# Self-attention of a Perceiver block: projection ahead of the products with V, residual added by VectorE, fewer normalisation chains

## The diff under test

The diff (a unit is `(kind, group of four tiles, part)`; TN prepares transposed halves of the input, QK and VV make queries, keys and values, WT the gate weights, XT the input of the feed-forward part):

- TensorE does the projection of tile s-3 ahead of the products with V of tile s-2, where it came behind them.
- The residual x and the bias row are no longer added by two products into PSUM. GpSimd adds the projection's bias to x once for each four tiles (`RESIDUAL`), and VectorE adds the projection out of PSUM to that, where ScalarE copied it out. The bias row's own product moves from ahead of the loop into step 1.
- The units of preparation are spread otherwise, V's parts later. VectorE makes the low halves of a step's units in the step after, ahead of its sum; ScalarE and GpSimd do their parts earlier in the step.
- Four chains in place of six: the second normalisation of one group of tiles shares a chain with the first of the next. Tiles 8 to 12 are weighted with one GpSimd product and one VectorE addition in place of two VectorE instructions for each tile. The transposes of tiles 4 to 7 (`XT 1`) move behind the loop.
- Six more warming products stand in the setup, two low-half transposes of tiles 4 to 7 come earlier on VectorE, and one wait for the weights' low half is later.

```diff
-    0: [("TN", 2, 0), ("TN", 2, 1)], 1: [("QK", 2, 0), ("VV", 1, 0)], 2: [("QK", 2, 1), ("VV", 1, 1)], 3: [("QK", 2, 2)],
-    4: [("QK", 2, 3), ("TN", 3, 0), ("TN", 3, 1)], 5: [("QK", 3, 0)], 6: [("QK", 3, 1), ("VV", 2, 0)], 7: [("QK", 3, 2), ("VV", 2, 1)],
-    8: [("QK", 3, 3)], 9: [("WT", 0, 0), ("WT", 0, 1)], 10: [("VV", 3, 0), ("WT", 0, 2)], 11: [("VV", 3, 1), ("WT", 0, 3)],
-    16: [("XT", 0, 0), ("XT", 0, 1)], 17: [("XT", 1, 0), ("XT", 1, 1)],
+    0: [("TN", 2, 0), ("TN", 2, 1)], 1: [("QK", 2, 0)], 2: [("QK", 2, 1)], 3: [("QK", 2, 2), ("TN", 3, 0)],
+    4: [("QK", 2, 3), ("TN", 3, 1)], 5: [("VV", 1, 0), ("QK", 3, 0)], 6: [("QK", 3, 1), ("VV", 1, 1)], 7: [("QK", 3, 2), ("VV", 2, 0)],
+    8: [("QK", 3, 3)], 9: [("VV", 2, 1), ("WT", 0, 0)], 10: [("WT", 0, 1), ("WT", 0, 2)], 11: [("VV", 3, 0)], 12: [("WT", 0, 3)],
+    13: [("VV", 3, 1)], 17: [("XT", 0, 0), ("XT", 0, 1)],
 }
-ENDING = [("XT", 2, 0), ("XT", 2, 1), ("XT", 3, 0), ("XT", 3, 1)]
+ENDING = [("XT", 1, 0), ("XT", 1, 1), ("XT", 2, 0), ("XT", 2, 1), ("XT", 3, 0), ("XT", 3, 1)]
...
-NORMS = [(0, 8), (8, 13), (13, 16)]
+WARM = (12, 6)
+RESIDUAL = {2: 0, 4: 1, 6: 2, 9: 3}
+GROUPS = [(0, 8), (8, 13), (13, 16)]
+WEIGHTED = {13: (0, 4), 14: (4, 8), 17: (8, 13)}
 CHAIN = 12
-AGGREGATED = [8, 16, 21, 26, 29, 32]
 ROOT_GUESS = 1597463007.0
 MAXIMA = [(0, 4), (4, 8), (8, 13), (13, 16)]
+
+
+def column_of(t, again):
+
+    lo, hi = next(g for g in GROUPS if g[0] <= t < g[1])
+    return lo + t + (hi - lo) * again
+
+
+SPANS = [(0, 8), (8, 21), (21, 29), (29, 32)]
+CHAINED = [[(0, 0)], [(0, 1), (1, 0)], [(1, 1), (2, 0)], [(2, 1)]]
 
...
+        def project(t):
+
+            for g in range(KT):
+                last = pe.matmul(Y_PS[:, 0:D], OT[:, t % 2, g, :], WP[:, g, :], start=(g == 0), stop=(g == KT - 1))
+            return last
+
+        busy(WARM[0])
+        for at, x in enumerate(SETUP):
             setup(x)
-        pe.wait_ge(sm["in_wp"], 16)
-        pe.wait_ge(sm["bp_row"], 2)
-        for g in range(KT):
-            last = pe.matmul(Y_PS[:, 0:D], OT[:, 0, g, :], WP[:, g, :], start=(g == 0), stop=(g == KT - 1))
-        last.then_inc(sm["bp_ps"], 1)
+            if at == 1:
+                busy(WARM[1])
         scores(0)
         for s in range(STEPS):
             if live(s + 1):
                 scores(s + 1)
+            if s == 1:
+                pe.wait_ge(sm["in_wp"], 16)
+                pe.wait_ge(sm["bp_row"], 1)
+                project(0).then_inc(sm["bp_ps"], 1)
+            if live(s - 3):
+                t = s - 3
+                if t == 0:
+                    pe.wait_ge(sm["bp_row"], 2)
+                pe.wait_ge(sm["ot"], t + 1)
+                need(pe, sm["y_sb"], t)
+                project(t).then_inc(sm["y_ps"], 1)
             if live(s - 2):
                 t = s - 2
...
                         last = pe.matmul(O_PS[row:row + 32, col:col + SQ], V[:, t // 4 % 2, 2 * (t % 4) + w, j, :],
                                          PT[:, t % 2, j, w * SQ:(w + 1) * SQ], start=True, stop=True, skip_group_check=True)
                 last.then_inc(sm["pv"], 1)
-            if live(s - 3):
-                t = s - 3
-                if t == 0:
-                    pe.wait_ge(sm["bp_row"], 3)
-                pe.wait_ge(sm["ot"], t + 1)
-                need(pe, sm["y_sb"], t)
-                pe.matmul(Y_PS[:, 0:D], CST[:, C_ID:C_ID + P], XN[:, t, :], start=True, stop=False)
-                pe.matmul(Y_PS[:, 0:D], ONE[0:1, :], BP[0:1, :], start=False, stop=False)
-                for g in range(KT):
-                    last = pe.matmul(Y_PS[:, 0:D], OT[:, t % 2, g, :], WP[:, g, :], start=False, stop=(g == KT - 1))
-                last.then_inc(sm["y_ps"], 1)
             for x in BESIDE.get(s, []):
...
                 act.wait_ge(sm["t_sub"], s + 1)
                 nc.scalar.activation(T[:, s % 3], T[:, s % 3], ACT.Exp, scale=1 / 16).then_inc(sm["t_exp"], 1)
-            if live(s - 3):
-                t = s - 3
-                act.wait_ge(sm["y_ps"], t + 1)
-                nc.scalar.activation(XN[:, t, :], Y_PS[:, 0:D], ACT.Copy).then_inc(sm["y_sb"], 1)
...
+            if s == 16:
+                act.wait_ge(sm["chain"], 2 * CHAIN)
+                centred(range(8, 13))
                 normal_again(range(0, 4))
-            if s == 16:
+            if s == 17:
                 normal_again(range(4, 8))
-            for x in BESIDE.get(s, []):
-                setup(x)
-        act.wait_ge(sm["chain"], CHAIN * 4)
-        normal_again(range(8, 13))
         setup(ENDING[0])
         setup(ENDING[1])
-        act.wait_ge(sm["chain"], CHAIN * 6)
-        normal_again(range(13, 16))
+        act.wait_ge(sm["chain"], 3 * CHAIN)
+        normal_again(range(8, 13))
         setup(ENDING[2])
         setup(ENDING[3])
+        act.wait_ge(sm["chain"], 4 * CHAIN)
+        normal_again(range(13, 16))
+        setup(ENDING[4])
+        setup(ENDING[5])
 
...
+                pool.wait_ge(sm["wg_clip"], 2)
+                pool.tensor_tensor(blk, blk, wide[1], ALU.mult).then_inc(sm["wg_val"], 1)
+            if s in RESIDUAL:
+                r = RESIDUAL[s]
+                pool.wait_ge(sm["bp_row"], 2)
+                pool.wait_ge(sm["tr_ps"], 2 * r + 2)
+                pool.tensor_tensor(XN[:, 4 * r:4 * r + 4, :], XN[:, 4 * r:4 * r + 4, :], BP[:, :].unsqueeze(1).broadcast_to([P, 4, D]), ALU.add)\
+                    .then_inc(sm["xp"], 1)
+            if 10 <= s < 14:
+                t = 4 * (s - 10)
...
+            if s in WEIGHTED:
+                lo, hi = WEIGHTED[s]
+                pool.wait_ge(sm["xz"], hi)
+                pool.tensor_tensor(XN[:, lo:hi, :], XN[:, lo:hi, :], LG[:, :].unsqueeze(1).broadcast_to([P, hi - lo, D]), ALU.mult)\
                     .then_inc(sm["xg"], 1)
-            for x in BESIDE.get(s, []):
...
+            v, t, r = WE[:, span], WU[:, span], WR[:, span]
+            for group, again in CHAINED[g]:
+                for i in range(*GROUPS[group]):
+                    c = column_of(i, again)
+                    dve.bn_aggr(MW[:, c, :], STAT[:, i, :]).then_inc(sm["aggr"], 1)
+            dve.wait_ge(sm["aggr"], hi)
+            dve.tensor_scalar(v, MW[:, span, 1], LN_EPS, None, ALU.add).then_inc(sm["chain"], 1)
...
-            dve.wait_ge(sm["xb"], i + 1)
-            dve.tensor_tensor(X[:, lo:lo + 4, :], XN[:, lo:lo + 4, :], X[:, lo:lo + 4, :], ALU.add).then_inc(sm["x2"], 1)
+            dve.wait_ge(sm["xb"], (hi - 1) // 4 + 1)
+            dve.tensor_tensor(X[:, lo:hi, :], XN[:, lo:hi, :], X[:, lo:hi, :], ALU.add).then_inc(sm["x2"], 1)
             dve.wait_ge(sm["x2"], i + 1)
-            for t in range(lo, lo + 4):
+            for t in range(lo, hi):
...
+                setup(x)
             if live(s - 1):
                 t = s - 1
...
+            if s == 1:
+                dve.wait_ge(sm["bp_ps"], 1)
+                dve.tensor_tensor(BP[:, :], Y_PS[:, 0:D], BP[:, :], ALU.add).then_inc(sm["bp_row"], 1)
             if live(s - 3):
                 t = s - 3
+                dve.wait_ge(sm["y_ps"], t + 1)
+                if t % 4 == 0:
+                    dve.wait_ge(sm["xp"], t // 4 + 1)
+                dve.tensor_tensor(XN[:, t, :], Y_PS[:, 0:D], XN[:, t, :], ALU.add).then_inc(sm["y_sb"], 1)
                 dve.wait_ge(sm["y_sb"], t + 1)
                 dve.bn_stats(STAT[:, t, :], XN[:, t, :]).then_inc(sm["y_stat"], 1)
...
-            for x in BESIDE.get(s, []):
-                setup(x)
             if s == 11:
                 dve.wait_ge(sm["y_stat"], 9)
-                scale_rows(*NORMS[0], 0)
-            if s == 13:
-                add_weighted(0)
+                scale_rows(0)
             if s == 14:
-                add_weighted(1)
-                dve.wait_ge(sm["y_stat"], 12 + 8)
-                scale_rows(*NORMS[0], 1)
+                add_weighted(0, 0, 4)
+            if s == 15:
+                add_weighted(1, 4, 8)
             if s == 16:
                 dve.wait_ge(sm["y_stat"], 14 + 8)
-                scale_rows(*NORMS[1], 2)
-                add_rows(range(8, 10))
-            if s == 17:
-                add_rows(range(10, 13))
-                dve.wait_ge(sm["y_stat"], 15 + 13)
-                scale_rows(*NORMS[1], 3)
+                scale_rows(1)
+            if s == 18:
                 maximum(0)
+                add_weighted(2, 8, 13)
         dve.wait_ge(sm["y_stat"], 16 + 13)
-        scale_rows(*NORMS[2], 4)
-        add_rows(range(*NORMS[2]))
+        scale_rows(2)
+        add_rows(range(*GROUPS[2]))
         dve.wait_ge(sm["y_stat"], 16 + 16)
-        maximum(1)
-        scale_rows(*NORMS[2], 5)
-        for i in range(2, len(MAXIMA)):
+        scale_rows(3)
+        for i in range(1, len(MAXIMA)):
             maximum(i)
```

(85 more changed lines are left out.)

12 lines of the change are left out of this document (1 added, 11 removed).

## The program it belongs to

```python
x = x + cross_attention(ctx_1024, layernorm(x), lens)     # 32 x 64 queries, 1601 keys, 16 heads
x = x + self_attention(layernorm(x))                      # this change
x = x + quantised_feed_forward(layernorm(x))

def self_attention(x):                                    # 32 sequences of 64, width 256, 16 heads of 16
    q, k, v = split(x @ W_w.T + W_b)
    w = softmax(q @ k.T / sqrt(256) + causal + bias)
    y = x + (w @ v) @ proj_w.T + proj_b
    return (y - mean(y)) / sqrt(var(y) + 1e-5) * ln_g + ln_b
```

## Where the time went without the edit

| | |
|---|---|
| time, median of 3 | 1654.8 us (1654.67 to 1655.96) |
| the profiled execution | 1654.98 us, span 1653.1 us |
| busy share of the span | TensorE 88%, VectorE 64%, ScalarE 55%, GpSimd 51% |
| first and last start of the score add (L1354, 16 of them) | 1284.6 and 1419.3 us |
| 1300 to 1340 us, of 40 us | TensorE 33.75 busy, VectorE 19.59, ScalarE 22.25, GpSimd 24.32, granted clock 0.87 |
| 1340 to 1380 us, of 40 us | TensorE 33.32, VectorE 21.61, ScalarE 21.93, GpSimd 31.21, granted clock 0.94 |
| 1380 to 1420 us, of 40 us | TensorE 27.43, VectorE 24.25, ScalarE 15.31, GpSimd 16.10, granted clock 0.63 |
| mean of one: score add, maximum, sum (L1354, L1358, L1363) | 1210, 1220, 1209 ns |
| mean of one: subtraction, multiplication (L1224, L1229) | 1901, 1902 ns |
| mean of one: bn_stats (L1369), copy of the projection (L1171) | 427, 379 ns |
| one chain of five tiles behind the loop (L1306 to L1319) | 1446.52 to 1449.38 us |

### One profiled run, no edit

One profiled execution on the slowest core, in us unless ns is written; L12 is line 12 of the kernel. 1 busy time (PEld: TensorE's weight loads), 2 busy tenths in 40 slices (PEclk: granted clock), 3 DMA queues, 4 the chain that ended last, 5 costly groups with the idle time before them and its releaser, 6 DMA issues. The chain is left out here.

```text
span 1653.1 us, 55403 instructions
## 1 busy us (share of the span) xinstructions
PE 1449.0 (88%) x24409; PEld 1001.8 (61%) x24409; DVE 1063.6 (64%) x1699; ACT 904.2 (55%) x1206; POOL 835.6 (51%) x555
## 2 busy tenths in 40 slices
PE   4789999999999999999999999999986786748508
PEld 2357777777677777777777776777763454424207
DVE  7756666666666666666666666666546455585984
ACT  1445666556666556565665555666654554324752
POOL 5567666555666665556666555666502665210000
PEclk9899999999999999999999999999997897668859
DMA  5553344445334444443454454334304220010001
GB/s 167 129 146 103 102 117 126 114 114 140 104 102 110 119 124 118 131 112 103 104 125 122 111 144 109 102 103 121 86 21 131 53 52 14 1 39 0 1 0 52
DMA packets 90494, 155.96 MB, mean 94 GB/s; under 512 B 16704, under 2 KB 55496, under 8 KB 90256
## 3 DMA queue, kind: packets, MB, share of 16 engines
q1 hardware_dynamic: 88256, 150.92, 35.0%
q10 hardware_dynamic: 2000, 1.51, 0.3%
HBM read 60.95 MB, written 2.20 MB: 38 GB/s over the span
## 5 line engine op out<-in xcount | busy, mean ns | idle before, releaser
L638 DVE TENSOR_REDUCE MXP<-W_PS 128x1 f32<-128x512 f32 x768 | 499.1, 687 | 283.7 <-PE W_PS L450 283.7
L534 ACT ACTIVATE PR<-S_PS 128x1024 f32<-128x1024 f32 (+1 forms) x416 | 424.6, 1022 | 259.3 <-PE S_PS L398 251.3
L344 POOL TENSOR_TENSOR K_HI<-K,MCOL 128x512 f16<-128x512 f32 (+1 forms) x224 | 219.1, 978 | 426.0 <-ACT K L542 424.8
L346 POOL TENSOR_TENSOR K_LO<-K,K_HI 128x512 f16<-128x512 f32 (+1 forms) x224 | 291.8, 1303 | 17.6
L450 PE MATMUL W_PS<-STK,QS 105*128 105x512 f16 (+1 forms) x1024 | 269.8, 335 | 9.0 <-POOL STK L371 4.8
L398 PE MATMUL S_PS<-QS,STK 105*128 105x128 f16 (+1 forms) x3328 | 256.1, 220 | 1.0 <-DVE QS L652 1.0
L413 PEld LDWEIGHTS O_PS<-PR,V 128*17 128x17 f32 x13312 | 191.2, 98 | 79.3 <-issue 59.5
L413 PE MATMUL O_PS<-PR,V 128*17 128x64 f32 x13312 | 231.7, 220 | 7.5 <-ACT PR L534 7.2
L433 PE MATMUL W_PS<-WV_HI,CTX_HI 128*128 128x256 f16 (+1 forms) x832 | 228.3, 274 | 1.6 <-DVE WV_LO L611 1.4
L398 PEld LDWEIGHTS S_PS<-QS,STK 105*128 105x128 f16 (+1 forms) x3328 | 201.3, 99 | 44.4 <-DVE QS L652 1.1
L433 PE MATMUL W_PS<-WV_HI,CTX_LO 128*128 128x256 f16 (+1 forms) x832 | 227.8, 274 | 0.0
(11 more groups left out here) (248 smaller groups left out, 1639.8 us busy)
## 6 DMA issues: line engine op xcount, KB each, us to landing
CTX<-in_ctx_t SPq DMA_DIRECT2D x64, 800.5 KB, 6.0
STK<-K_HI SPq DMA_DIRECT2D x256, 128.0 KB, 2.5
STK<-K_HI SPq DMA_DIRECT2D x256, 72.1 KB, 2.1
STK<-K_LO SPq DMA_DIRECT2D x128, 128.0 KB, 2.7
STK<-K_LO SPq DMA_DIRECT2D x128, 72.1 KB, 2.1
QSTK<-STK SPq DMA_DIRECT2D x12, 192.0 KB
SQS<-QK_HI SPq DMA_DIRECT2D x32, 64.0 KB, 2.2
X<-in_x SPq DMA_DIRECT2D x1, 1536.0 KB, 15.7
```

The source lines that it names most:

```text
L344: pool.tensor_tensor(K_HI[:, m, lo:hi], k32, zero, ALU.add).then_inc(k_hi, 1)
L346: pool.tensor_tensor(K_LO[:, m, lo:hi], k32, K_HI[:, m, lo:hi], ALU.subtract).then_inc(k_lo, 1)
L534: nc.scalar.activation(PR[0:m, par, :], S_PS[par][0:m, :], ACT.Exp).then_inc(p_sb, 1)
L638: dve.tensor_reduce(MXP[:, j, at:at + 1], bank[:, :], AX.X, ALU.max).then_inc(mx_done, 1)
```

## Measured

The changed kernel takes 1615.94 us (median of 4, 1614.82 to 1617.39) against 1655.18 us for the kernel before on the same chip.

A forecast was written before the change was run, and what follows sets the result against it. The prediction took in-order waits, not any engine, to bound the self-attention loop. It summed 18 (loop) + 5 - 2 (behind the loop) + 1 (setup) = 22 us, so 1633 us, range 1619 to 1648.

The forecast's parts named there:

- No engine is the limit, in-order waits are: Self-attention loop: no engine limits it; in-order waits make each step 9.0 us, where VectorE has about 4.5 us of work.
- Half of the 36.3 us that VectorE waited for the copy of the projection, about 18 us: Self-attention loop: early projection saves half of VectorE's 36.3 us of waits, about 18 us; TensorE's and GpSimd's work replaces some.
- Low halves a step later: Loop: later low halves stall units needing their banks; with a lower clock, 22 us lost, 1659 us; chance of slower 0.06.
- The residual and bias products, 27 us of TensorE's busy time: Self-attention loop: removing these products takes 13.2 and 14.0 us off TensorE's busy time, 1.7 us a tile.
- the feared loss: Loop: less TensorE work lowers its granted clock for longer; with later low halves, 22 us lost, 1659 us; chance of slower 0.06.
- Behind the loop, two chains fewer and the weighting on GpSimd for 5 us, less 2 us for transposes: Behind the loop: two fewer chains (some 3 us each) and GpSimd's weighting gain 5 us; transposes moved there cost 2 us.
- The setup, 1 us: Setup ahead of the loop: the change gives perhaps 1 us.

## Review

### Why the kernel became 39.2 us faster, and why the forecast had 22

**The main cause.** The change took waits out of VectorE's order in the loop that pipelines the tiles. From the first to the last score add the loop fell from 134.7 to 103.0 us, 31.7 of the 39.2 us, while VectorE's work grew from 75.2 to 78.5 us: its idle time fell by 35.1 us. Its waits for the projection fell by 26.1 us (40.1 before, 14.0 after) and those for the high halves of the units of preparation (ScalarE makes them, and VectorE the low halves from them) by 10.6 us (13.3 before, 2.7 after); its wait for the exponential grew by 4.6 us, and small ones fell by 3.0 us. Runs bear out both. With ScalarE's copy put back into the changed kernel it took 1638.5 us, 22.6 more, and VectorE's waits for the projection were 29.5 us again (7.5 us of the longer loop are a slower addition that the edit brought along); with the projection put back behind the products with V it took 1627.9 us, 11.9 more, with 26.1 us of these waits; with the units and their low halves put back 1626.4 us, 10.5 more, with 15.4 us of waits for high halves.

**No single part carries the 26.1 us.** Before, each step ran through TensorE's products with V, the residual, the bias and the projection product, and ScalarE's copy, to the statistics on VectorE, and the next score add stood behind those. In the kernel before, the early order alone gave no difference that can be told from none (ratio 0.9991, 0.9966 to 1.0016); its trace shows ScalarE's copy behind its output copy and its exponential, and VectorE's waits for it at 49.6 us. Early order and a copy by VectorE together gave 11.3 us, the residual and bias products left out alone 15.7 us. The single undoings in the changed kernel (22.6, 11.9, 10.5, 6.1 and 1.5 us for copy, order, units, two idle products and the setup's low halves) add up to 52.6 us, more than the whole 39.2: the parts overlap and can't be summed.

**A part that no run put back.** From the score add of tile 12 to that of tile 15 the kernel before took 33.7 us and the changed kernel 21.3, 12.4 of the loop's 31.7 us. Of these, 8.0 us are the shorter wait for the projection (9.8 to 1.8). But in the kernel before one of the six chains of twelve short instructions, 3.1 us, and a weighted addition with its statistics, 2.7 us, also stood on VectorE ahead of the last score add; in the changed kernel the chain is gone and the addition comes behind the loop. VectorE's busy time in the whole loop still grew, by the twelve additions of the projection of 0.4 us each among others. What fewer chains and the moved weighting are worth by themselves is not shown.

**"No engine is the limit, in-order waits are": right.** VectorE was idle for 59.6 of 134.7 us, and taking waits away shortened the loop: 35.1 us less of idleness, 31.7 us less of loop. No engine was saturated afterwards either, TensorE with 77.1 and GpSimd with 88.7 of 103.0 us.

**"Half of the 36.3 us that VectorE waited for the copy of the projection, about 18 us": this is the step that failed.** It was a term mis-sized: the loop gave 31.7 us. I expected TensorE and GpSimd to take over as limits once the wait was gone. GpSimd was indeed busy for 88.7 of the 103.0 us afterwards, so it is near to being the limit, but it got there only after 31.7 us had gone. And the forecast had taken 36.3 us of waits from a window that ended at 1400 us and knew one kind of wait only; up to the last score add there were 40.1 us of that kind, of which 26.1 went, and 13.3 us for high halves, of which 10.6 went.

**Low halves a step later: named on the wrong side.** The forecast had them only as a way to lose time, by stalling the units that need their banks. Together with the new placement of the units they gained: with both put back the kernel was 10.5 us slower, and VectorE waited 15.4 us for high halves where it waits 2.7 in the changed kernel. Placement of units and low halves was undone together, so how the 10.5 us divide between them stays open.

**The residual and bias products, 27 us of TensorE's busy time: right not to count them in full.** Left out of the kernel before (whose result then lacks the residual and the bias) they shortened its loop by 13.6 us. Two products of the same size whose result is not used, put into the changed kernel, lengthened its loop by 1.9 us; they took 22.1 us, but TensorE was busy only 6.8 us more: with the granted clock at 0.89 in place of 0.83 its other work was faster (a product of the projection 434 ns in place of 513). How much of the distance from 1.9 to 13.6 us is their place and how much the clock stays open.

**The clock: over the whole loop the feared loss did not come.** The granted clock over the loop is 0.80 before and 0.83 after, though TensorE is busy 23.8 us less. It fell in the first four steps, from 0.81 to 0.65, and rose in the others, from 0.88 to 0.97 between the score adds of tiles 4 and 12 and from 0.60 to 0.67 behind that. With two unused products a tile put in it is 0.89 over the loop, and the kernel is still 6.1 us slower.

**Behind the loop, two chains fewer and the weighting on GpSimd for 5 us, less 2 us for transposes: near in size, and in part by luck.** 2.1 us were measured. But only one chain is missing behind the last score add, where there were four and are three; the other was in the loop. A weighted addition with its statistics, 4.0 us there, came out of the loop in its place. And VectorE waited 8.79 us for the last projection, with ScalarE's normalisations of tiles 8 to 12 and 0 to 3 ahead of the copy that the products with V need.

**The setup, 1 us: mis-sized, 5.7 us were measured.** TensorE waited there 7.98 us for the low halves of tiles 4 to 7, which stood on VectorE behind the normalisation of eight later tiles. With just these two low halves put back into the old place, the setup took 3.0 us more and the loop and the part behind it the same; the kernel's medians were 1.5 us apart, hardly more than their scatter. Where the other 2.7 us of the setup come from was not tried. The forecast looked at the loop and read no row of the setup.

### What to carry to other kernels

In a loop that pipelines tiles over four in-order engines, take the engine whose order holds the step's first instruction, divide its idle time by what ended each wait, of every kind, and let the window begin and end with the loop's own first and last instruction: here 35.1 of 59.6 us of idleness went, about three fifths and not the half of one kind of wait, before another engine (GpSimd, 86% busy) came near to being the limit. Move each consumer a step behind its producer, and let the engine that needs a result read it itself; here an early product gave no difference that could be told from none while a copy of it stood in another engine's order behind work on a later tile. Look also for work that stands ahead of the loop's last instruction, such as a chain, and can be merged or moved behind it. Price such parts together, since one by one they showed anything from no difference to 22.6 us.

### What the runs showed of the hardware

An addition of 128x256 float32 on VectorE took 405 ns on average with one operand in PSUM and 1056 ns with both in SBUF, beside a busy GpSimd. Two of the second kind and the GpSimd instructions beside them, from the timeline of the changed kernel with ScalarE's copy put back (start, duration):

```profile
1349.90 2.35 POOL L1266 TENSOR_TENSOR XN<-XN,BP 128x1024 f32<-128x1024 f32 x1
1350.10 2.43 DVE L1410 TENSOR_TENSOR XN<-YC,XN 128x256 f32<-128x256 f32 x1 [2.59 <-ACT YC L1196]
...
1359.17 0.43 DVE L1410 TENSOR_TENSOR XN<-YC,XN 128x256 f32<-128x256 f32 x1 [1.92 <-ACT YC L1196]
1359.19 2.63 POOL L1271 TENSOR_TENSOR X<-X,LB 128x1024 f32<-128x1024 f32 x1
```

Where GpSimd's instruction had begun first, VectorE's took 2.43 us and ended 0.28 us behind it; where VectorE's began first, it took 0.43 us and GpSimd's addition of the same size took 2.63 us instead of 2.35.

The Trainium skill, page "SBUF — State Buffer", section "Who interferes with whom", says that a VectorE instruction with two SBUF inputs contends with a GpSimd instruction that reads SBUF, and that the order of issue decides which of them blocks. The trace agrees, with 2.43 us for VectorE's where GpSimd had begun first and 0.43 us where VectorE had. Here an addition that reads the projection from PSUM thus cost VectorE 651 ns a tile less on average than one that reads a copy in SBUF, beside the wait. The changed kernel has two such additions as well: its weighted additions of 128x1024, with both operands in SBUF, took 2730 ns on average where those of the kernel before took 1224 ns.
